# Two fused transformer layers: one tile's experts computed unsorted, the others sorted in groups of three and four tiles, with new buffers and a new order of work

**Trace summary.** The page is one execution under the profiler, slowest core; times in us unless marked ns, Lnnn a source line. Parts: engine busy times, 40 slices in busy tenths (PEclk is TensorE's granted clock), DMA queues, the critical chain, the costliest instruction groups (busy, mean ns, idle before and its releaser), DMA issues. The chain is left out here.

```text
span 471.9 us, 6596 instructions
## 1 busy us (share of the span) xinstructions
PE 365.6 (77%) x2078; PEld 287.3 (61%) x2082; DVE 295.2 (63%) x752; ACT 174.6 (37%) x295; POOL 81.0 (17%) x124
## 2 busy tenths in 40 slices
PE   0789999999998890796997998874999256815985
PEld 0457677777987880543586987763577145705773
DVE  3135453633211104349986899878497999998983
ACT  2153452433533310231345455622344333131574
POOL 5500140262000017372000000074010000000000
PEclk9999999999999997596998999997999869765998
DMA  8985345268299943089257776556152004320101
GB/s 260 375 275 172 95 151 158 86 211 285 65 287 328 291 141 134 11 279 368 78 154 237 238 248 218 189 162 219 33 169 90 11 11 140 93 97 7 50 2 56
DMA packets 70809, 76.38 MB, mean 162 GB/s; under 512 B 5356, under 2 KB 69496, under 8 KB 70776
## 3 DMA queue, kind: packets, MB, share of 16 engines
q1 hardware_dynamic: 65912, 67.80, 45.1%
q10 hardware_dynamic: 3328, 3.97, 2.5%
q0 software_dynamic: 1536, 4.20, 2.5%
HBM read 66.91 MB, written 9.04 MB: 161 GB/s over the span
## 5 line engine op out<-in xcount | busy, mean ns | idle before, releaser
L882 PE MATMUL GU<-xgT,ew_ring 128*128 128x128 f32 x480 | 59.9, 279 | 9.5 <-issue 5.4
L882 PEld LDWEIGHTS GU<-xgT,ew_ring 128*128 128x128 f32 x480 | 56.4, 193 | 14.6 <-issue 8.2
L611 ACT ACTIVATE pT<-T 128x512 f32<-128x512 f32 x64 | 31.8, 514 | 85.5 <-PE T L821 66.0
L821 PE MATMUL T<-ident,row 128*128 128x128 f32 (+1 forms) x208 | 34.1, 290 | 27.0 <-DVE row L1155 24.9
L1115 DVE MAX8 cand_h<-fold 128x8 f32<-128x801 f32 x56 | 54.2, 984 | 0.0
L839 PE MATMUL O<-pT,v_ring 128*128 128x128 f32 (+1 forms) x416 | 52.7, 285 | 1.9 <-ACT pT L611 1.7
L839 PEld LDWEIGHTS O<-pT,v_ring 128*128 128x128 f32 (+1 forms) x416 | 50.8, 200 | 4.2 <-issue 3.6
L807 PE MATMUL S<-k_ring,xT 128*128 128x400 f32 (+2 forms) x128 | 49.4, 523 | 3.1 <-ACT xT L596 3.1
L807 PE MATMUL S<-k_ring,qT 128*128 128x400 f32 (+2 forms) x128 | 48.7, 536 | 2.6 <-ACT qT L665 2.6
L835 PE MATMUL O<-v_ring,pT 128*128 128x256 f32 (+1 forms) x208 | 49.7, 381 | 0.0
L988 DVE CUSTOM_DVE_ANT_0 row<-S,mask_add 128x400 f32<-128x400 f32 (+2 forms) x32 | 18.4, 575 | 48.6 <-PE S L807 44.1
(11 more groups left out here) (153 smaller groups left out, 496.5 us busy)
## 6 DMA issues: line engine op xcount, KB each, us to landing
v_ring<-ctx SPq DMA_DIRECT2D x36, 512.0 KB
ew_ring<-Wg SPq DMA_DIRECT2D x30, 256.0 KB, 3.4
ew_ring<-Wu SPq DMA_DIRECT2D x30, 256.0 KB, 3.9
ew_ring<-Wd SPq DMA_DIRECT2D x30, 256.0 KB, 4.8
k_ring<-ctxT SPq DMA_DIRECT2D x16, 400.0 KB, 4.6
xg<-xs SPq DMA_DIRECT2D x30, 128.0 KB, 4.1
ys<-y_sb SPq DMA_DIRECT2D x30, 128.0 KB, 4.5
k_ring<-ctxT SPq DMA_DIRECT2D x8, 402.0 KB, 6.3
```

Source lines behind the costliest of these rows:

```text
L611: act.activation(pT[0:r, i % NPT, :, :].rearrange("p a s -> p (a s)")[:, 0:w], t_bank("pT", *key)[0:r, 0:w], ACT.Copy).then_inc(pTe_done, 1)
L821: mm = pe.transpose(t_bank(*step)[0:r, a * P:(a + 1) * P], src[:, m * P:m * P + r], ident[:, :])
L882: mm = pe.matmul(gu_bank(*key)[:, a * F + f * P:a * F + (f + 1) * P], ew_ring[:, w % NW, a, k, f * P:(f + 1) * P], xgT[:, i % NXGT, k, :], ...
```

**Old kernel.**

| | before |
|---|---|
| median of 3 runs | 474.13 us (473.98 to 475.46) |
| profiled execution | 473.72 us, span 471.9 us |
| TensorE matmul busy | 365.6 us, 77% |
| VectorE busy | 295.2 us, 63% |
| ScalarE busy | 174.6 us, 37% |
| GpSimd busy | 81.0 us, 17% |
| DMA | 76.38 MB, mean 162 GB/s |
| mean granted TensorE clock | 0.913 of full |

**Computes.**

```python
def _L0_xattn_ref(h, mem, mask):                 # mem: 4 x 1601 x 256
    scores = einsum('bsd,bmd->bsm', h, mem) / sqrt(D)
    attn = softmax(where(mask[:, None, :], scores, -1e30))
    return where(any(mask), einsum('bsm,bmd->bsd', attn, mem), 0)
def _L0_ffn_ref(x, Wr, Wg, Wu, Wd):              # 8 experts, top 2, F = 256
    topk_w, topk_idx = top_k(softmax(x @ Wr), 2); topk_w /= sum(topk_w)
    for i in range(8):
        w_i = sum(topk_w * (topk_idx == i))
        output += w_i * ((silu(x @ Wg[i]) * (x @ Wu[i])) @ Wd[i])
    return output
def _L1_xattn_ref(x, W_qkv, W_o, ...):           # K_mem = V_mem = mem
    scores = coef * einsum('bsd,bnd->bsn', x @ W_qkv.T[:, :D], K_mem)
    thr = top_k(scores, 54)[0][..., -1:]
    att = softmax(where(scores < thr, -inf, scores))
    return einsum('bsn,bnd->bsd', att, V_mem) @ W_o.T
def _L1_ffn_ref(x, w1, w2):                      # int8 rows, ternary weights
    return bitlinear(gelu(bitlinear(x, w1)), w2) # hidden width 1024

x = x + _L0_xattn_ref(_layernorm(x), ctx, mask)
x = x + _L0_ffn_ref(_layernorm(x), Wr, Wg, Wu, Wd)
x = x + _L1_xattn_ref(_layernorm(x), W_qkv, W_o, ..., ctx, ctx)
x = x + _L1_ffn_ref(_layernorm(x), w1, w2)
```

**Modification.**

- Tile 0's rows are not sorted. All eight experts run on its normed rows as they stand, and VectorE adds each result with the row's weight for that expert, or zero (`comb`).
- Tiles 1 to 3 and 4 to 7 form the sorted groups, with 13 and 15 expert tiles.
- Tiles 0 and 1 are normed each by itself, the others by pairs. VectorE does the norm's last step in place of GpSimd.
- The sums of `pvm` have a PSUM bank of their own, the other uses of the former two O banks share one.
- Keys have four places for each attention, values of the first attention four, instead of rings of five. The expert weights' ring goes from 4 to 3, the gathered rows' from 4 to 3; the mask has one buffer for two.
- Loads of sorted rows and stores of expert results are issued by ScalarE instead of SyncE.
- The ORDER is new. Tile 0's experts run between the first attention's tiles 1 to 4; its second attention, top 54 and feed-forward layer come before group 1's experts.

```diff
+DENSE = 1
+ROWS = [(0,), (1,), (2, 3), (4, 5), (6, 7)]
+ROW_OF = {t: u for u, ts in enumerate(ROWS) for t in ts}
-GROUPS = [(0, 1), (2, 3)]
+GROUPS = [(1, 2, 3), (4, 5, 6, 7)]
-NK, NV, NW, NXG, NY, NYG = 5, 5, 4, 4, 3, 4
+NW, NXG, NY, NYG = 3, 3, 3, 4
...
+max1.2 exp1.2 xT.2.0 pT.1.1.2 ldv.1.1.0 pvm.1.1.1 pTe.1.1.2 xTe.2.0 coef_e pT.1.1.3 coef s1.3.0 pTe.1.1.3 router.0
+s1.3.1 ldk.1.2.0 s1e.3.0 rt1.0 GU.2.0 ldk.1.2.1 ldv.1.1.1 s1e.3.1 egap.0 rt2.0 GU.2.1 silu.2.0 s1.3.2 mul.2.0 silu.2.1
...
+norm.2.2 qT.0 ldk.1.3.3 s1e.5.3 pT.1.4.1 max1.5 qTe.0 xT.2.2 exp1.5 wqs.2 s3.0.0 wqb.2 s3.0.1 xTe.2.2 pvm.1.4.0
...
+maxH.0.0 scat.3.0 pairL.0 ldv.3.0.0 s1.6.1 ldv.3.0.1 scat.2.1 s1e.6.0 repH.0.0 pvm.1.4.2 scat.1.0 maxH.0.1 scat.2.0
...
+GU.0.2 silu.0.1 maxH.0.6 mul.0.1 merge.0 thr.0 s1e.7.0 exp3.0 down.0.1 stats.2.3 pT.1.6.0 aggr.2.3 var.2.3 wl.0.4
...
+xgl.1.6 s3.1.0 norm.3.2 silu.1.3 mul.1.3 s3.1.1 ldk.3.1.0 s3e.1.0 xgl.1.7 s3.1.2 ldk.3.1.1 s3e.1.1 s3.1.3 ldk.3.1.2
...
-        k_ring = sb("k_ring", [P, NK, KC, 402])
-        v_ring = sb("v_ring", [P, NV, 4, D])
+        k_sb = sb("k_sb", [P, 2, NKC, KC, 402])
+        v_sb = sb("v_sb", [P, 22, D])
-        mask_add = sb("mask_add", [P, 2, RW], BF16)
+        mask_add = sb("mask_add", [P, RW], BF16)
...
-        O_bank = [bank("O0"), bank("O1")]
+        O_bank = bank("O")
+        A_bank = bank("A")
...
-                elif op == "norm":
-                    for j in range(TB):
-                        last = pool.tensor_scalar(rows[:, j, :], x_res[:, 2 * b + j, :], mv[:, l - 1, b, j, 0:1],
-                                                  rstd[:, l - 1, b, j:j + 1], ALU.subtract, ALU.mult)
...
                     i = EW_USE[step]
-                    sp.wait_ge(tile_done, n("pos", g))
-                    e = sp.value_load(tile_e[0:1, g, j:j + 1], min_val=0, max_val=E - 1)
+                    if g < NG:
+                        sp.wait_ge(tile_done, n("pos", g))
+                        e = sp.value_load(tile_e[0:1, g, j:j + 1], min_val=0, max_val=E - 1)
...
+                elif op == "xgl":
+                    act.wait_ge(xs_out[g], 16 * 2 * GT[g])
+                    if i >= NXG:
+                        act.wait_ge(xgT_done, n("xgT", *XG_BY[i - NXG][1:]))
+                    act.dma_start(xg[:, i % NXG, :], xs[j * P:(j + 1) * P, :]).then_inc(xg_in[i % NXG], 16)
...
             def o_free(step):
                 i = O_USE[step]
-                if i < 2:
+                if i < 1:
                     return
-                op, *key = O_BY[i - 2]
+                op, *key = O_BY[i - 1]
...
+                    if key[0] < NG:
+                        pe.wait_ge(xgTe_done, n("xgTe", *key))
+                        cols = xgT[:, XGT_USE[("xgTe", *key)] % NXGT, :, :]
+                    else:
+                        pe.wait_ge(xTe_done, n("xTe", 2, ROW_OF[key[0] - NG]))
+                        cols = x_cols(2, (key[0] - NG,))
...
+                elif op == "norm":
+                    dve.wait_ge(rstd_done, n("rstd", l, u))
+                    for t in ROWS[u]:
...
+                        last = dve.tensor_scalar(x_row(l, t), x_res[:, t, :], mv[:, l - 1, t, 0:1], rstd[:, l - 1, t:t + 1],
+                                                 ALU.subtract, ALU.mult)
...
+                elif op == "comb":
+                    g, e = key
+                    t = g - NG
+                    dve.wait_ge(down_done, n("down", g, e))
...
+                    dve.scalar_tensor_tensor(out=x_res[:, t, :], in0=O_bank[:, 0:D], scalar=w_all[:, t, e:e + 1],
+                                             in1=x_res[:, t, :], op0=ALU.mult, op1=ALU.add).then_inc(comb_done, 1)
```

More of the change, by code:

```diff
@@ L69 @@
[L69 to L73, removed]
@@ L183, in ring, with batch_rows @@
     return by, {step: i for i, step in enumerate(by)}
+def batch_rows(b):
+    return sorted({ROW_OF[t] for t in (2 * b, 2 * b + 1)})
 T_BY, T_USE = ring("xT", "pT", "xgT", "q4", "h4T")
 S_BY, S_USE = ring("s1", "s3", "up")
[L188 to L193, removed]
-O_BY = list(O_USE)
+O_BY, O_USE = ring("router", "rank", "wqs", "down", "qT", "wo", "dn")
+A_BY = [step[1:3] for step in STEPS if step[0] == "pvm" and step[3] == 0]
+A_USE = {step: i for i, step in enumerate(A_BY)}
 PT_BY, PT_USE = ring("pTe")
@@ L197 @@
 HID_BY, HID_USE = ring("silu")
-XT_BY, XT_USE = ring("xTe")
-K_BY, K_USE = ring("ldk")
-V_BY, V_USE = ring("ldv")
+V3_BY = [step for step in STEPS if step[0] == "ldv" and step[1] == 3 and step[3] < NU - 1]
+V3_USE = {step: i for i, step in enumerate(V3_BY)}
 EW_BY, EW_USE = ring("wl")
@@ L205 @@
 YG_BY, YG_USE = ring("gat")
-XN_BY = [step for step in STEPS if step[0] == "norm" and step[1] != 2]
-XN_USE = {step: i for i, step in enumerate(XN_BY)}
 def two_layers(nc, x, ctx, ctxT, mask, Wr, Wg, Wu, Wd, WqT, WoT, beta_q, beta_k, gate, log_tau, w1T, w2T, out):
@@ L281, in two_layers @@
         oh = sb("oh", [P, NT, 2, E])
+        w_all = sb("w_all", [P, DENSE, E])
         sel = sb("sel", [P, len(GROUPS), max(GT) + 1, E], BF16)
@@ L326, in two_layers @@
         ys = [nc.dram_tensor(f"ys{g}", (NTILE[g] * P, D), F32).ap() for g in range(len(GROUPS))]
-        x_in = [sem(f"x_in{b}") for b in range(B)]
-        k_in = [sem(f"k_in{i}") for i in range(NK)]
-        v_in = [sem(f"v_in{i}") for i in range(NV)]
+        x_in = [sem(f"x_in{u}") for u in range(len(ROWS))]
+        k_in = [sem(f"k_in{i}") for i in range(2 * NKC)]
+        v_in = [sem(f"v_in{i}") for i in range(NU + 3)]
         ew_in = [sem(f"ew_in{i}") for i in range(NW)]
@@ L397, in p_row, with x_row, x_cols, v_rows @@
             return row3[:, t % 4, :]
-        def x_rows(l, b):
-            return xn2[:, TB * (b % 2):TB * (b % 2) + TB, :] if l == 2 else xn[:, XN_USE[("norm", l, b)] % 2, :, :]
+        def x_row(l, t):
+            return xn2[:, t % 4, :] if l == 2 else xn[:, l // 2, t % TB, :]
+        def x_cols(l, ts):
+            slot = {1: 0, 2: 1 + ts[0] // TB % 2, 3: 3}[l]
+            return xT[:, slot, :, ts[0] % TB * P:(ts[0] % TB + len(ts)) * P]
+        def v_rows(l, t, u):
+            first = 4 * u if l == 1 else 4 * NU - 3 + (4 * (V3_USE[("ldv", 3, t, u)] % 2) if u < NU - 1 else 8)
+            return v_sb[:, first:first + len(UNITS[u]), :]
+        def v_sem(l, t, u):
+            if l == 1:
+                return v_in[u], 16 * (t // 2 + 1)
+            if u == NU - 1:
+                return v_in[NU + 2], 16 * (t + 1)
+            i = V3_USE[("ldv", 3, t, u)]
+            return v_in[NU + i % 2], 16 * (i // 2 + 1)
         def halves(rows):
@@ L770, in o_free @@
                     pe.wait_ge(wsum_taken, n("wqs", *key))
+                elif op == "down" and key[0] >= NG:
+                    pe.wait_ge(comb_done, n("comb", *key))
                 elif op == "down":
@@ L778, in o_free, with a_free @@
                     pe.wait_ge(fin_done, n("fin", *key))
+            def a_free(l, t):
+                i = A_USE[(l, t)]
+                if i < 1:
+                    return
+                before_l, before_t = A_BY[i - 1]
+                if before_l == 1:
+                    pe.wait_ge(x1_done, n("x1", before_t))
+                else:
+                    pe.wait_ge(aTe_done, n("aTe", before_t))
             pe.wait_ge(consts, N_CONSTS)
@@ L783, in _ @@
                 if op == "xT":
-                    l, b = key
+                    l, u = key
+                    ts = ROWS[u]
                     t_free(step)
-                    pe.wait_ge(norm_done, n("norm", l, b))
-                    rows = x_rows(l, b)
+                    pe.wait_ge(norm_done, n("norm", l, u))
                     for k in range(KC):
-                        for i in range(TB):
-                            mm = pe.transpose(t_bank(*step)[:, (TB * k + i) * P:(TB * k + i + 1) * P],
-                                              rows[:, i, k * P:(k + 1) * P], ident[:, :])
+                        for i, t in enumerate(ts):
+                            c0 = (len(ts) * k + i) * P
+                            mm = pe.transpose(t_bank(*step)[:, c0:c0 + P], x_row(l, t)[:, k * P:(k + 1) * P], ident[:, :])
                     mm.then_inc(xT_done, 1)
@@ L896, in _ @@
                     pe.wait_ge(wqa_done, n("wqa", *key))
-                    pe.matmul(o_bank(*step)[:, 0:2], ones[:, :], wabs[:, 0:2], start=True, stop=True) \
+                    pe.matmul(O_bank[:, 0:2], ones[:, :], wabs[:, 0:2], start=True, stop=True) \
                       .then_inc(wqs_done, 1)
                 elif op == "qT":
-                    b = key[0]
+                    u = key[0]
+                    w = len(ROWS[u]) * P
                     o_free(step)
-                    pe.wait_ge(xTe_done, n("xTe", 3, b))
+                    pe.wait_ge(xTe_done, n("xTe", 3, u))
                     pe.wait_ge(fixed_in, 32)
@@ L905, in _ @@
                         for k in range(KC):
-                            mm = pe.matmul(o_bank(*step)[:, j * S:(j + 1) * S], wq_sb[:, k, j * P:(j + 1) * P],
```

(55 more changed lines are left out.)

496 lines of the change are left out of this document (243 added, 253 removed).

**Outcome.** The kernel now needs 3.2% less time.

The changed kernel takes 460.73 us (median of 4 runs, 455.92 to 462.86) against 474.06 us before (473.72 to 475.46), a ratio of 0.968 with a 95% interval of 0.960 to 0.976. The profiled execution took 459.84 us, its span is 458.1 us against 471.9.

The account below looks back on a forecast made before the run. TensorE bounds the kernel first, then VectorE from the top-54 searches to the last threshold, before a tail. 472 + 26 of later start - 35 of shorter stage = 463 us in the trace; predicted 464 us timed, 451 to 475.

Parts of the forecast that it names:

- The mechanism: Top-54 searches, 173.07 us in all, start late and VectorE sets their pace; one of eight moves into its idle time.
- 26 us of later start: Ahead of the second search: 47 us of added TensorE work against about 16 and some 5 us recovered; start near 231.
- 35 us of a shorter stage: From the first remaining search to the last threshold: 203 us instead of 238 us.
- The length of that stage: Remaining searches, paced by VectorE: 203 us instead of 238, with as little idle time as before, somewhat less.
- 30 us of work gone: VectorE in the search stage: minus 21.6 us search, about 8 small steps, 3 products and updates; plus about 3 norms.
- The start of that stage: Remaining searches start about 26 us later, near 231 us instead of 205.
- 47 us more of TensorE work ahead: Before the second search: 27 us of expert tiles at 3.05 us each, and 20 us for tile 0's own last layer.
- 21 us of gaps closed: TensorE before the second search: about 16 us gap filled, some 5 us from a shorter start and half-clock stretches.
- The norms: VectorE takes back about 3 us of norms, which GpSimd did in 1.29 us each off the main path.
- The way to the other side: Full first half: search steps between score evictions and one output bank stop TensorE, 20 us more, 480 us; slower 0.13.
- The tail: After the last threshold: stays near 30 us, with four tiles' feed-forward layers now ending there.

**Why the prediction was right.**

It said 464 us, 451 to 475; measured were 460.73 us.

- **The mechanism, shown.** It argued that VectorE sets the pace once the top-54 searches start, and that taking one of eight out of that stage is worth more than the delay of its start. The main cause of the result is that this stage got shorter by more than it starts later: from its first search to the last round it was 235.7 us before and 194.3 us after, and it began at 233.0 us instead of 206.8. Tile 0's search put back into it made the changed kernel 44 and 46 us slower in two orders. In the second of them 27 us is more work for VectorE, the search with its small steps, and 19 us is more idle time, the fault of the order. Fifteen additional searches of 0.98 us in tile 5 made the kernel 15.7 us slower. For tiles 4 to 7 VectorE is busy 93.8 of 94.9 us.
- **Where it does not hold in full.** The stretch of tiles 1 to 3 is not set by VectorE's load alone. With half of tile 0's experts left out it began 4.5 us earlier and ended at the same time. With 1.7 us of VectorE's work moved to ScalarE it took 97.3 us as before.
- **The size: partly luck.** In the trace the prediction added 26 us of later start and took off 35 us of a shorter stage; measured are 26.2 and 41.4 us, and 1.4 us more of tail. The right range hides errors in the terms that pull in opposite directions, and the 21.6 us of busy time that left the stage would alone not have paid for the 26.2 us of later start. What turned the sum is 19.8 us less idle time, of which the prediction had 5.
- **The length of that stage: the term that was mis-sized.** The prediction gave it 203 us, 178 of VectorE's work and 25 idle, "with as little idle time as before, somewhat less". Measured are 194.3 us, with 185.8 of work and 8.5 idle. Its 30 us of work gone were right by the durations of the instructions (31 us: search 21, the rest 10), but about 9 us of this came back because neighbouring instructions overlap less in the new order. It had no reason for the idle time to fall by 20 us. In the changed kernel 6 us hang on the norms: with these on GpSimd the idle time of tiles 1 to 7 was 12.2 us instead of 6.2. For the rest the traces show which waits went, mostly those for the experts' `silu` (8.8 us, now 1.8), for evicted scores (6.4) and for gathered rows (4.1). How much of this the order and how much the fixed places of keys and values bring was not taken apart.
- **The start of that stage: the number right, its account half right.** Forecast were 47 us more of TensorE work ahead against 21 us of gaps closed, and a start at 231 us; it was 233.0. The trace has 209.9 us of TensorE work ahead instead of 170.7, 39 us more, and 23.1 us without work instead of 36.1, so +39 - 13 = +26. But TensorE alone does not set that start. With four of tile 0's eight experts left out, 9 us of TensorE's busy time, it came only 4.5 us earlier and the kernel ended no sooner (457.2 against 457.8 us). With tile 0's last layer taken away from the front it came 0.8 or 6.4 us earlier. Waits of the order hold it as well, such as ScalarE's 5.7 us behind a load of sorted rows: with these loads and the stores of expert results issued by SyncE the stage began 5.4 us earlier in the one profiled execution.
- **The norms.** They were counted as 3 us that VectorE takes back. The work is that small (four norms of 408 ns in the stage), but the sign of the whole was wrong: with norms back on GpSimd the changed kernel is 5.6 us slower, and with them on VectorE alone the kernel before is 3.6 us faster. So they are 4 to 6 of the 13 us that the change gained. A norm is on the way to the next search, and there 0.4 us against 1.29 us for each tile counts more than the load.
- **The way to the other side.** It was that searches between the evictions stop TensorE in the first part, and that one output bank makes each expert wait for its eviction, 480 us. The first mechanism is there: fifteen more searches in tile 0's place cost 13.7 us, and TensorE waits for an eviction and a product behind them. With just tile 0's own search its price is small: TensorE waits 0.4 us for evictions between 112 and 160 us, and spreading the search over 176 places of the order instead of 104 gained nothing. It is not nothing, for with the search taken away from there TensorE was busy 33.3 us between 112 and 148 us in both such orders, instead of 31.5 us. For the eviction of an expert's result TensorE waits 1.4 us in the whole trace.
- **The tail.** Forecast about 30 us, measured 30.8.

**What to carry to other kernels.**

When one engine is idle in the first half and full in the second, work out which pieces of its late work could have their inputs early, and what it takes to bring them there; here the way was to compute eight expert tiles unsorted instead of a share in sorted ones. The Trainium skill, "Perfetto Trace Analysis", Optimization Strategy, says the same of kernels whose busiest engine changes over time: interleave the regimes; this case agrees, with 3% in all, the norms included. Price a microsecond place by place, with dummy steps: the same fifteen VectorE steps cost 15.7 us late, 13.7 us in a dense early place and 4.7 us, less surely, in a loose one. A small step that stands between two stages is to be placed by its latency, and not by the load of the engine that does it: the norms were worth 3.6 and 5.6 us on the busier engine. And when a stage gets shorter, look at its idle time apart from its work: here the idle time gave as much as the work.

**What the runs showed of the hardware that was not expected.**

An expert tile's 16 products took 3.76 us instead of 1.95 us in the same run, after tile 0's last layer was taken from the front. The timeline of TensorE in the run whose order puts tile 0's search and last layer beside tile 1's search, and the windows around it (PEclk is the number before the DMA share):

```profile
193.93 3.75 PE L908 MATMUL GU<-xgT,ew_ring 128*128 128x128 f32 x16 [3.23 <-issue]
...
203.19 3.76 PE L908 MATMUL GU<-xgT,ew_ring 128*128 128x128 f32 x16 [0.56 <-ACT xgT L619]
...
219.21 1.95 PE L908 MATMUL GU<-xgT,ew_ring 128*128 128x128 f32 x16
```

```profile
190.00:212.00 22.00, 15.41 (x63) 13.14 (x62) 1.24 (x3) 2.19 (x6) 8.98 (x10) 0.55 0.73 244
212.00:232.00 20.00, 18.32 (x107) 14.44 (x106) 11.15 (x26) 7.36 (x18) 2.41 (x3) 0.99 0.78 242
```

The granted clock is 0.55 of full in the first stretch, so mostly the level of 1.2 GHz, and 0.99, the level of 2.4 GHz, in the second; idle times of 3.23 us and 0.56 us stand before the two slow groups. TensorE was busy 15.41 us of the first stretch with 63 matmuls; in the changed kernel it was busy 15.71 us from 190 to 212 us with 103, at 0.84. That the search stage did not start much earlier with less work in front of it is probably due to this in part: some of what remained ran at half the clock. No run holds the clock fixed to show it. And a norm of 128 x 256 elements took 1,287 ns on GpSimd and 408 ns on VectorE, three times less; the Trainium skill, "GPSIMD Engine Reference", Engine selection, puts elementwise work with one input on GpSimd at roughly line rate, beside about two times slower for two inputs. Here the measurement decides against it for a step with one tile as input, two operations and two scalars by row.
